# Attention operand stacks with rows six partitions apart, and layer 1's stacks stored in halves

### What is the reference?

```
q, k, v = split(modulate(ln(x)) @ W_qkv + b_qkv)     # 4 x 16 heads x 512 rows x 16 places
attn = softmax(q @ k.T * scale)                      # float32 in the reference
x = x + gate * ((attn @ v) @ W_proj + b_proj)
```

### What does the change do?

Stack row of product `t` and place `d` was `16t + d` and becomes `6d + t`, so that a copy writes partitions t, t+6, ..., t+90. For layer 1 the free axis of a stack is laid out as (8 pairs of heads, 2 halves of rows, 2 heads, 256 rows) in place of (16 heads, 512 rows), and the parts of steps 2 and 3 are written with both heads' 256 rows side by side. A copy of those steps then moves 128 runs of 512 elements (1 KB) where it moved 256 runs of 256 elements (512 B). The number of copies, their bytes and their order stay, as do the matmuls' shapes.

```diff
+        def by_half(stack):
+            return stack.rearrange("r h n -> r (h n)").rearrange("r (i s c n) -> r i s c n", i=HC, s=2, c=KC)
+
+        kst1, qst1 = by_half(kst), by_half(qst)
+
+        def part_of(part, k, i):
+            if i < 2:
+                return part[:, k, i:i + 1, :]
+            return part[:, k].rearrange("p c n -> p (c n)").rearrange("p (s c n) -> p s c n", s=2, c=KC)[:, i % 2]
+
+        def keys_of(rows, h, g, k0, n):
+            if g < A0:
+                return kst[rows, h, k0:k0 + n]
+            return kst1[rows, h // KC, keys_half(g), h % KC, k0 % HALF:k0 % HALF + n]
+
+        def queries_of(rows, h, g, q):
+            return qst[rows, h, q] if g < A0 else qst1[rows, h // KC, 0, h % KC, q]
...
             def stack_side(side, dst, part, terms, ready, i):
-                ch, cs = stacked(i)
                 for t, k in sorted(enumerate(terms), key=lambda term: term[1]):
                     e.wait_ge(ready, PARTS * i + k + 1)
-                    to = dst[HD * t:HD * (t + 1), :, cs].rearrange("d (i c) n -> d i c n", c=KC)[:, :, ch, :]
-                    ld(to, part[:, k, ch, cs], stack[i if side == "k" else min(i, 2)])
+                    to = dst[t:ROWS:NTERM]
+                    if i < 2:
+                        to = to.rearrange("d (i c) n -> d i c n", c=KC)[:, :, i:i + 1, :]
+                    else:
+                        to = by_half(to)[:, :, i % 2]
+                    ld(to, part_of(part, k, i), stack[i if side == "k" else min(i, 2)])
...
-                f, to = qf[:, ch, cs], [qpart[:, k, ch, cs] for k in range(PARTS)]
+                f, to = qf[:, ch, cs], [part_of(qpart, k, i) for k in range(PARTS)]
...
-                        ins = mm(R[:, m % 2, n * w:(n + 1) * w], qst[0:deep, h, q0:q0 + P],
-                                 kst[0:deep, h, P * kt[0]:P * kt[0] + w])
+                        ins = mm(R[:, m % 2, n * w:(n + 1) * w], queries_of(slice(0, deep), h, g, slice(q0, q0 + P)),
+                                 keys_of(slice(0, deep), h, g, P * kt[0], w))
```

More of the change, by code:

```diff
@@ L486, in _ @@
                     m, n = max_rows(g)
-                    heads = slice(head(g, 0, 0), head(g, G - 1, SETS - 1) + 1, KC)
                     if g == 0:
                         e.wait_ge(zero_q, 1)
-                    ld(qst[ROWS:ROWS + PARTS, heads, queries(c)], mrow[0:m, g % 2, 0:n], mr_in[g % 2])
+                    if g < A0:
+                        to = qst[ROWS:ROWS + PARTS, head(g, 0, 0):head(g, G - 1, SETS - 1) + 1:KC, queries(c)]
+                    else:
+                        to = qst1[ROWS:ROWS + PARTS, :, 0, parity(g), queries(c)]
+                    ld(to, mrow[0:m, g % 2, 0:n], mr_in[g % 2])
                 elif step == "fc2" and i[0] >= 2:
@@ L702, in key_parts @@
                 ch, cs = stacked(i)
-                f, to = kf[:, ch, cs], [kpart[:, k, ch, cs] for k in range(PARTS)]
+                f, to = kf[:, ch, cs], [part_of(kpart, k, i) for k in range(PARTS)]
                 e.wait_ge(k_act, i + 1)
@@ L1068, in scores @@
                         h = head(g, per * i + j, 0) if g < A0 else head(g, j, i)
-                        ins = mm(A[:, m % 2, j * w:(j + 1) * w], kst[:, h, k0:k0 + P], qst[:, h, queries(c)])
+                        ins = mm(A[:, m % 2, j * w:(j + 1) * w], keys_of(slice(0, P), h, g, k0, P),
+                                 queries_of(slice(0, P), h, g, queries(c)))
                     ins.then_inc(st_full, 1)
```

### What did one profiled run look like?

The page is one execution under the profiler, slowest core; times in us unless marked ns, Lnnn a source line. Parts: engine busy times, 40 slices in busy tenths (PEclk is TensorE's granted clock), DMA queues, the critical chain, the costliest instruction groups (busy, mean ns, idle before and its releaser), DMA issues.

```text
span 283.7 us, 4567 instructions; the slowest of 8 cores (274.4 to 283.7 us)
## 1 busy us (share of the span) xinstructions
PE 235.7 (83%) x1694; PEld 148.1 (52%) x1694; DVE 162.8 (57%) x326; ACT 107.5 (38%) x220; POOL 71.2 (25%) x143
## 2 busy tenths in 40 slices
PE   0789766799999999988899889188399988784996
PEld 0635611354446536456278678056276665533984
DVE  7423968557888784651746530058436885488310
ACT  2011002348775656634460241006035655242431
POOL 7208911164111310033000304021205751402100
PEclk9999965599999999999999999759869999999799
DMA  6999999833000000000000009905910000000000
GB/s 117 273 262 252 229 264 205 328 113 114 2 3 1 3 0 3 0 3 1 0 0 0 2 17 119 86 0 194 205 17 1 4 4 5 0 0 3 0 18 18
DMA packets 12987, 20.33 MB, mean 72 GB/s; under 512 B 1493, under 2 KB 10405, under 8 KB 12197
## 3 DMA queue, kind: packets, MB, share of 16 engines
q1 hardware_dynamic: 12965, 20.04, 31.2%
HBM read 14.12 MB, written 0.26 MB: 51 GB/s over the span
## 4 chain that ended last, share of the span: by engine, by line
PE 45%; DVE 11%; DMA 6%; issue 3%; ACT 3%; POOL 3%; SPq 1%; POOLq 0%; DVEq 0%; ACTq 0%
PE PB L969 12%; PE A L969 10%; PE OA L969 9%; PE R L969 9%; DMA qst<-qpart 3%; DMA qst<-mrow 3%; DVE cmax L829 2%; PE MI L1151 2%; DVE wide L830 2%; DVE stat L643 1%; DVE tok L654 1%; DVE cqt L846 1%; DVE x L769 1%; POOL rstd L511 1%; DVE nmax L727 1%
## 5 line engine op out<-in xcount | busy, mean ns | idle before, releaser
L727 DVE TENSOR_REDUCE nmax<-R 128x1 f32<-128x512 f32 (+1 forms) x96 | 62.4, 686 | 26.4 <-PE R L969 25.0
L916 ACT ACTIVATE ring<-A 128x512 f32<-128x512 f32 x96 | 52.1, 596 | 33.9 <-PE A L969 32.3
L969 PE MATMUL R<-kst,qst 128*128 128x512 bf16 (+1 forms) x128 | 38.9, 386 | 12.8 <-DMA qst<-qpart 9.8
L969 PE MATMUL A<-qst,kst 128*128 128x256 bf16 (+1 forms) x256 | 32.0, 259 | 6.8 <-DMA qst<-mrow 6.6
L969 PE MATMUL OA<-ring,vaug 128*32 128x256 f32 (+1 forms) x512 | 30.7, 342 | 0.3 <-ACT u L923 0.3
L969 PEld LDWEIGHTS A<-qst,kst 128*128 128x128 bf16 x256 | 20.6, 103 | 16.9 <-DMA qst<-mrow 7.5
L969 PEld LDWEIGHTS R<-kst,qst 128*128 128x128 bf16 (+1 forms) x128 | 11.1, 103 | 32.6 <-DVE nmax L727 15.8
L561 POOL TENSOR_SCALAR mpart<-nmax 128x8 bf16<-128x8 f32 x16 | 3.2, 200 | 77.8 <-DVE nmax L727 52.8
L510 POOL TENSOR_SCALAR rstd<-mv 128x2 f32<-128x2 f32 (+1 forms) x12 | 2.3, 191 | 79.3 <-DVE mv L646 79.2
L908 ACT CAST mrow<-MI 12x256 bf16<-12x256 f32 (+1 forms) x16 | 4.8, 300 | 44.2 <-PE MI L969 44.1
L969 PEld LDWEIGHTS OA<-ring,vaug 128*32 128x32 f32 x512 | 12.7, 112 | 9.5 <-issue 6.4
(11 more groups left out here) (178 smaller groups left out, 398.6 us busy)
## 6 DMA issues: line engine op xcount, KB each, us to landing
w<-in_w SPq DMA_DIRECT2D x4, 1024.0 KB, 9.2
kst<-kpart SPq DMA_DIRECT2D x24, 128.0 KB, 6.3
qst<-qpart SPq DMA_DIRECT2D x18, 128.0 KB, 8.6
ada_b<-in_ada_b SPq DMA_DIRECT2D x2, 1024.0 KB, 13.4
w_pqc<-in_pqc SPq DMA_DIRECT2D x2, 768.0 KB, 10.0
rowv<-in_rowv SPq DMA_DIRECT2D x2, 640.0 KB, 11.1
ada_a<-in_ada_a SPq DMA_DIRECT2D x2, 512.0 KB, 11.5
w_qk<-in_qk SPq DMA_DIRECT2D x2, 512.0 KB, 6.1
```

What stands on the lines that cost most here:

```text
L727: e.tensor_reduce(to, r, AX.X, ALU.max, negate=True).then_inc(s_max, 1)
L916: e.activation(ring[:, m % RING, :], A[:, m % 2, :], ACT.Exp).then_inc(exp_done, 1)
L969: return e.matmul(o, l, r, start=start, stop=stop, skip_group_check=True)
```

### How long did it take before?

| what | us |
|---|---|
| time, median of 3 runs | 297.24 (281.76 to 299.79) |
| profiled execution, own time | 285.47 |
| its span, slowest core (3) | 283.7 |
| spans of the 8 cores | 274.4 to 283.7 |
| TensorE (PE) busy | 235.7 (83%) |
| VectorE (DVE) busy | 162.8 (57%) |
| ScalarE (ACT) busy | 107.5 (38%) |
| GpSimd (POOL) busy | 71.2 (25%) |

### Did it help?

The edit saved 3.9% of the run time.

| what | before | after |
|---|---|---|
| time, us | 297.24 at first, 291.15 with a fourth run (281.76 to 299.79) | 272.36 (271.74 to 272.66), 4 runs |
| profiled execution, own time, us | 285.47 | 272.37 |
| span of the slowest core, us | 283.7 (core 3) | 270.6 (core 7) |
| mean span of the 8 cores, us | 278.6 | 267.0 |
| PE busy, us | 235.7 (83%) | 231.2 (85%) |

The ratio of after to before is 0.961, 95% interval 0.951 to 0.971. The change is faster.

The account below looks back on a forecast made before the run. It took TensorE's stream to bound the kernel. Gains of 5.5 + 1.5 + 1 + 1 = 9 us, of which it counted 8, led from the profiled 285.47 us to 277 us, between 270 and 289 us.

Parts of the forecast that it names:

- TensorE stands still for layer 1's copies: Start of layer 1's attention: last query copy lands 9.17 us after issue, on the chain of waits; TensorE idle 6.55 us.
- The double run lifts the rate: Layer 1's twelve copies: 1 KB runs move 182 GB/s, not 105, so 1.57 MB need about 8.6 us, not 15.
- Whether spread partitions are written faster: Layer 0's start: partitions six apart against sixteen neighbours, shown by no row; 1 us of the 3.2 us wait allowed.
- 5.5 of 6.55 us: Start of layer 1's attention: the part of TensorE's idle time before the query copies land that was counted as gain.
- 1.5 us back through the clock: Eight float32 matmuls just behind layer 1's gap, 3.41 us: shorter idle time keeps the clock up, returning 1.5 us.
- 1 us off the wait for mrow: Later in layer 1: faster key copies take 1 us off the 4.76 us wait for the small mrow copy.
- The other side: Layer 0's 24 copies land later by more than layer 1 gains: 292 us; slower by over 2% had chance 0.05.

### Why was the prediction right in direction and short in size, and wrong in its cause?

The time fell from 285.47 us (the profiled execution; the two runs of before that the ratio takes are 281.76 and 285.07) to 272.36, ratio 0.961 (0.951 to 0.971). The forecast was 277 us within 270 to 289, faster by over 2%. **The main cause is that a copy's 16 target partitions are no longer neighbours.** With that alone the kernel took 274.43 us, ratio 0.972 (0.960 to 0.984), and layer 1's stretch from the first copy to the first attention matmul fell from 16.9 to 9.8 us; with the 1 KB runs alone it took 280.77 us, ratio 0.990, and the stretch stayed at 15.2 us. Both together: 9.7 us. That the forecast had the direction right and the time within its range was luck as to the cause: the part of the change that it built on gives a ratio of 0.990 by itself, and the gain came from the other part, for which it had 1 us.

- *TensorE stands still for layer 1's copies, and this is on the path.* Right. It waited 6.55 to 7.36 us on the eight cores; after the change it waits for none of them.
- *The double run lifts the rate, from 105 to about 182 GB/s, since a stretch of layer 0 with 1 KB copies moved 182.* This step failed. 1 KB runs to neighbouring partitions moved 116 GB/s. The 182 GB/s were those of a mixed stretch, 26 to 30 us: a weight load of 512 KB issued at 13.0 us landed at 29.6 us, one of 768 KB at 26.9 us, and from 28.2 us on a load of 1 MB and two of rows were under way, so their bytes were counted as the copies'. The landing times held the clue: in layer 1 the landing grew from 3.7 us for the first of twelve copies to 9.2 us for the last (core 3; 3.6 to 9.8 on core 6), which is 0.50 to 0.56 us per copy, while they were issued 0.65 us apart. So each took 1.15 to 1.2 us for its 128 KB, which is 108 to 114 GB/s, with the DMA engines at a share of 1.0.
- *Whether spread partitions are written faster no row shows; 1 us is allowed for it in layer 0.* This was the term that carried the gain, and it was given to the wrong layer. Layer 1's stretch gained 7.2 us. In layer 0 the median landing of the second set's key copies is 10.9 us before and 10.4 after in the mean of the cores, sooner on six cores and later on two; TensorE's wait for the query copies there is 2.9 us before and 2.6 after in the mean. The mean time up to layer 1's first copy is 167.3 and 166.6 us; kernels with an equal layer 0 differ by more among themselves (166.0 to 168.4). A gain in layer 0 isn't shown.
- *Taken for the gain: 5.5 of 6.55 us.* All of it came; the mean over the cores is 7.2 us, the largest part of what the sum lacked.
- *1.5 us back through the clock.* Right, and a little small. Over the 6 us behind the idle time the granted clock was 0.51, its lower level (1.2 GHz), and eight float32 matmuls took 3.60 us; after the change it was 1.00 and they took 1.89. From layer 1's first attention matmul to the w_qk matmuls behind it TensorE took 9.3 to 10.8 us before and 7.9 after, 2.0 us less in the mean. When the idle time was brought back with six copies more that nobody reads, issued ahead of the query copies (3.7 to 4.0 us of waiting), those matmuls again took 3.2 to 3.6 us and the time was 277.83 us.
- *1 us off the wait for mrow, the small copy that each group's scores wait for.* About right. Before, two cores waited 3.7 and 4.8 us for mrow and the other six 1.2 to 1.7 us for the second half's key copies, 2.2 us in the mean; after, five cores wait 0.4 to 2.4 us for mrow and none for key copies, 1.0 us in the mean.
- *The other side: spread partitions written more slowly, 292 us.* The runs show the reverse: a copy with nothing queued ahead landed in 2.3 us with its rows spread and in 3.6 to 3.7 with neighbours. The 292 us also lay outside the stated range, which ended at 289.

What neighbours share is narrowed further by where the copies land. With layer 1's rows two apart (within 32 partitions) the query copies landed in 2.5 to 2.9 us, with rows three apart (within 48) in 3.2 to 4.0 us, and TensorE waited 0.5 to 0.7 us again. So it is not distance. The Trainium skill, page SBUF — State Buffer, section Door 1: The DMA port swizzle, says that groups of four neighbouring partitions, and those 32 further on, share one of 16 ports, and gives 16 neighbours 4 ports and about 109 GB/s. By that rule the trace agrees: 103 to 109 GB/s with neighbours and 512 B runs, and 116 to 117, a little above it, with 1 KB runs. By a count worked out from that page's table, neighbours put 4 of a copy's 16 partitions on the busiest port, three apart up to 3, two and six apart 2. The landing medians follow that order: 8.2 to 8.8, 3.5 to 3.6, and 2.4 to 2.7 us. So does the first copy, which nothing was queued ahead of: 3.6 to 3.7, 2.7 to 2.8, and 2.3 to 2.5 us. The port as such is the page's; the runs show the rates and their order. The Trainium skill, page DMA: Bandwidth & Descriptors, section Specifications, puts the smallest transfer for full rate at 512 B. No run here shows the full rate, as spread copies go at the pace of their issue; that 512 B runs are no hindrance agrees with the trace, where with rows spread the query copies landed in 2.4 to 2.6 us with 512 B runs and in 2.3 to 2.5 with 1 KB.

Open: about half a microsecond of the 3.7 us won behind the copies (2.0 up to the w_qk matmuls, of which the eight float32 matmuls are 1.6, and waits of 1.2 in the mean) is unaccounted, and within what cores differ by. Whether the longer runs gain anything beside the spread rows isn't resolved: 274.43 against 272.36 us, from different sets of runs whose ranges nearly touch, and mean spans of 266.4 against 267.0 us. A copy confined to still fewer groups than neighbours are was not tried.

### What carries over to other kernels?

When a copy fills few partitions, ask which partitions, before asking how long its runs are: 128 KB to 16 neighbours took 1.15 to 1.2 us, to 16 rows two or six apart no more than the 0.63 us between issues. If the contraction's order of rows is free, as it is here, interleaving the pieces costs no instruction. To find a rate from a profile, use a stretch in which only the copies in question are in flight, or the growth of their landing times; the rate of a mixed stretch can't be given to one of them. And an idle gap of TensorE of 4 to 7 us is worth more than its length: here 1.3 to 2 us more in the clock behind it.

### What did the runs show of the hardware?

- 16 DMA engines can report a busy share of 1.01 and move 109 GB/s, where with another choice of target partitions they move 170 to 176 at a share of 0.62 to 0.63. The share is time in which a transfer is under way, not throughput.
- The rate doesn't rise steadily with the distance of the partitions: three apart was slower than two apart (157 to 160 against 168 to 175 GB/s, median landing 3.5 to 3.6 against 2.5 to 2.7 us).
- With neighbouring targets, halving the number of runs (256 to 128) changed the rate by only about a tenth (from 103 to 109 up to 116 to 117 GB/s).
- 3.7 to 4.0 us without a matmul sufficed for the next float32 block to be slowed from 1.89 to 3.2 to 3.6 us; 0.5 to 0.7 us, with three apart, left it at 1.89 us on seven of the eight cores and 3.02 us on the other.
